# Moving the tails of two late attentions, by batch entry, beside their loops in a decoder kernel

**Profile.** The page is one execution under the profiler, slowest core; times in us unless marked ns, Lnnn a source line. Parts: engine busy times, 40 slices in busy tenths (PEclk is TensorE's granted clock), DMA queues, the critical chain, the costliest instruction groups (busy, mean ns, idle before and its releaser), DMA issues.

```text
span 484.2 us, 7494 instructions
## 1 busy us (share of the span) xinstructions
PE 426.3 (88%) x2868; PEld 270.2 (56%) x2868; DVE 304.9 (63%) x708; ACT 206.0 (43%) x267; POOL 143.4 (30%) x137
## 2 busy tenths in 40 slices
PE   5898999999999997889999878698677999987984
PEld 5675635445554565757678355344434445656874
DVE  4789976686666764316112587953697877338754
ACT  1775713333333321153324297573154445546320
POOL 3226647777777764100202100000200000005111
PEclk9989999999999999899999887999999999999998
DMA  8612000000041111600530520000000000010000
GB/s 309 262 43 66 1 1 1 1 1 1 0 173 45 45 45 41 220 9 1 115 53 18 67 35 3 2 4 0 1 0 3 2 2 1 2 35 1 1 1 22
DMA packets 8079, 19.78 MB, mean 41 GB/s; under 512 B 1958, under 2 KB 3974, under 8 KB 7526
## 3 DMA queue, kind: packets, MB, share of 16 engines
q1 hardware_dynamic: 8044, 19.30, 13.6%
HBM read 17.26 MB, written 1.15 MB: 38 GB/s over the span
## 4 chain that ended last, share of the span: by engine, by line
PE 63%; DVE 21%; issue 5%; POOL 5%; ACT 4%; DMA 1%; SPq 0%; DVEq 0%; POOLq 0%; ACTq 0%
PE ps L1377 61%; DVE ps L1174 3%; DVE mx_a L1178 2%; DVE big L987 2%; POOL big L588 2%; ACT big L767 1%; DVE ps L982 1%; PE ps L1389 1%; POOL rstd L525 1%; DVE big L1059 1%; POOL big L595 1%; PE ps L1762 1%; DMA ident<-in_ident 1%; DVE big L1336 1%; DVE big L1050 1%
## 5 line engine op out<-in xcount | busy, mean ns | idle before, releaser
L1377 PE MATMUL ps<-big,late 128*32 128x256 f32 (+4 forms) x800 | 101.0, 382 | 11.4 <-DVE mid L908 4.9
L1377 PEld LDWEIGHTS ps<-big,late 128*32 128x32 f32 (+3 forms) x800 | 38.9, 117 | 52.0 <-issue 22.0
L793 ACT ACTIVATE big<-ps 128x1024 f32<-128x1024 f32 x48 | 48.9, 1023 | 40.9 <-PE ps L1377 40.4
L1377 PE MATMUL ps<-late,big 128*128 128x128 f32 (+1 forms) x448 | 64.1, 275 | 2.5 <-DVE mx_x L1174 2.2
L523 POOL TENSOR_SCALAR vareps<-meanvar 128x4 f32<-128x4 f32 (+2 forms) x11 | 2.5, 231 | 198.3 <-DVE meanvar L885 194.6
L731 ACT ACTIVATE big<-ps 128x1024 f32<-128x1024 f32 x32 | 32.8, 1024 | 65.2 <-PE ps L1377 61.0
L1377 PEld LDWEIGHTS ps<-late,big 128*128 128x128 f32 (+1 forms) x448 | 44.7, 152 | 25.8 <-issue 21.0
L588 POOL TENSOR_TENSOR big<-big 128x512 f32<-128x512 f32 x32 | 41.0, 1282 | 28.1 <-DVE big L1059 28.1
L1174 DVE CUSTOM_DVE_ANT_0 ps<-ps,big 128x512 f32<-128x512 f32 x64 | 42.6, 719 | 10.0 <-PE ps L1377 9.9
L1059 DVE TENSOR_SCALAR big<-big 128x1024 f32<-128x1024 f32 x32 | 27.6, 864 | 33.3 <-ACT big L731 33.3
L1377 PE MATMUL ps<-ident 128*128 128x128 f32 x232 | 29.8, 290 | 5.7 <-DMA ident<-in_ident 5.7
(11 more groups left out here) (255 smaller groups left out, 691.2 us busy)
## 6 DMA issues: line engine op xcount, KB each, us to landing
attn_w<-in_w_x SPq DMA_DIRECT2D x1, 2560.0 KB, 12.9
big<-parts_kx SPq DMA_DIRECT2D x18, 128.0 KB
late<-in_w_up SPq DMA_DIRECT2D x1, 2048.0 KB, 8.5
late<-in_w_dn SPq DMA_DIRECT2D x4, 512.0 KB, 4.0
attn_w<-in_w_up SPq DMA_DIRECT2D x1, 1024.0 KB, 7.5
attn_w<-in_w_dn SPq DMA_DIRECT2D x1, 1024.0 KB, 9.5
big<-mid SPq DMA_DIRECT2D x24, 32.0 KB, 1.8
parts_kx<-ctx_r SPq DMA_DIRECT2D x1, 768.0 KB, 3.3
```

The lines of the kernel that those rows point to most:

```text
L793: nc.scalar.activation(ex1[:, n % 3, :].rearrange("p (r n) -> p r n", r=2), ps[:, 2 * (n % 2):2 * (n % 2) + 2, :], ACT.Exp, scale=scale).t ...
L1377: return nc.tensor.matmul(o, lhsT, rhs, start=start, stop=stop, skip_group_check=shared)
```

**Starting point.**

| what | us |
|---|---|
| median of 3 runs | 485.38 |
| profiled execution, its own time | 486.05 |
| profiled execution, its span | 484.2 |
| TensorE matmul busy (PE) | 426.3 (88%) |
| TensorE weight load busy (PEld) | 270.2 (56%) |
| VectorE busy (DVE) | 304.9 (63%) |
| ScalarE busy (ACT) | 206.0 (43%) |
| GpSimd busy (POOL) | 143.4 (30%) |

**Computes.**

```python
x = ln(x + ssm(x))                 # state-space block
x = ln(x + cross_attention(x, ctx))
x = ln(x + moe_top2(x))
x = ln(x + self_attention(x))      # "a": 256 keys
x = ln(x + masked_attention(x, ctx, mask))   # "x": 512 keys, mask on keys
x = ln(x + moe_top6(x))            # 32 experts of 64, top 6 by groups, plus a shared expert

# both attentions
logits = einsum('bshd,bthd->bhst', q, k)     # scaled or masked
out = einsum('bhst,bthd->bshd', softmax(logits), v) @ Wo + bo
# the last sublayer
h = square(relu(x @ up)) * combine[:, :, None]     # combine from the router
x = ln(x + (h @ down) + square(relu(x @ shared_up)) @ shared_down)
```

**Modification.**

- a: entry 0's output rows are turned at step 9, its attention product made at steps 11 and 12, its sum and norm beside steps 13 to 15. After the loop, entry 0's query product goes first and entry 1's tail follows among x's first row products.
- x's query parts: split by entry. VectorE copies the first of four head groups, GpSimd the other three (before: VectorE all four, both entries at once). Spreads go by two heads instead of four.
- x's maxima: groups of 4 heads instead of 8 (8 groups instead of 4); 18 rows ahead instead of 24; up to three rows in a step. ScalarE negates the maxima out of PSUM and GpSimd splits them; before, VectorE did both.
- Entry 0's router ends beside x's last steps. All squares are on ScalarE. The last stage's units and gates are reordered, and norms of the last sublayers are cut into statistics and scaling with gates between.
- Early: the loads `quads` of the state-space block share two semaphores instead of four, and their order is different.

```diff
-HALVES = ("post4_0", "post4_1", "post5_0", "post5_1")
+HALVES = ("post3_0", "post3_1", "post4_0", "post4_1", "post5_0", "post5_1")
...
-        AHEAD = {"a": 24, "x": 24}
+        GROUP = {"a": 8, "x": 4}
+        AHEAD = {"a": 24, "x": 18}
...
-        TURNED = {"a": (10, 14), "x": (21, 30)}
-        BESIDE = {"aT": 22, "y": 23, "xT": 26, "router": 27}
+        TURNED = {"a": 9, "x": 19}
+        BESIDE = {"a": {"aT": 11, "y": 12}, "x": {"aT": 20, "y": 21, "xT": 24, "router": 25}}
...
+        XT_AFTER, ROUTER_AFTER = 6, 7
+        SECOND = {"xT": 1, "q": 3, "parts": 5}
...
             for kind, i, q in QUADS:
+                name, turn = QUAD_SEMS[q]
+                if turn == 2:
+                    sp.wait_ge(S[name], 16 * 2 * PARTS)
...
         # GpSimd
-            root("post3")
-            pool.wait_ge(norm_out, normed_tiles("post3"))
+            def gather_fours(b, fs):
+                cols = slice(b * T, (b + 1) * T)
+                pool.wait_ge(S["x_q_parts"], PARTS * (b + 1))
+                for f in fs:
+                    for i in range(PARTS):
+                        nc.gpsimd.tensor_copy(fours[32 * i:32 * i + 32, f, cols],
+                                              parts1["qx"][32 * f:32 * f + 32, i, cols]
+                                              ).then_inc(S["x_fours_pool"], 1)
+                        pool.wait_ge(S["x_fours_pool"], PARTS * (3 * b + f - 1) + i + 1)
+            root("post3_0")
+            gather_fours(0, (1,))
+            root("post3_1")
+            gather_fours(0, (2, 3))
+            pool.wait_ge(norm_out, normed_tiles("post3_1"))
             nc.gpsimd.tensor_tensor(resid[:], x[:], rv4("bo1"), ALU.add).then_inc(S["res_ready"], 1)
+            def minus_parts(k):
+                m, done = k % 2, S["x_nm_done"]
+                src, parts = nm[0:GROUP["x"], m, :], nmp[0:GROUP["x"], m, :, :]
+                pool.wait_ge(S["x_nm_ps"], k + 1)
...
+                nc.gpsimd.tensor_copy(parts[:, 0, :], src).then_inc(done, 1)
+                pool.wait_ge(done, PARTS * k + 1)
+                link(nc.gpsimd.tensor_tensor(src, src, parts[:, 0, :], ALU.subtract))
+                nc.gpsimd.tensor_copy(parts[:, 1, :], src).then_inc(done, 1)
+                pool.wait_ge(done, PARTS * k + 2)
+                nc.gpsimd.tensor_tensor(parts[:, 2, :], src, parts[:, 1, :], ALU.subtract
+                                        ).then_inc(done, 1)
+            pool.wait_ge(S["res_ready"], 5)
+            gather_fours(1, (1, 2, 3))
+            for k in range(groups("x")):
+                minus_parts(k)
...
-            squared(0)
-            squared(1)
...
         # VectorE
-            attend("a", 1.0)
-            add_and_norm(7, "a_y_ps", 1, 4, "post3")
-            dve.wait_ge(S["qk_ps"], 7)
-            split(ps[:, 4, :], [parts1["qx"][:, i, :] for i in range(3)], cv[:, 0, :], S["x_q_parts"],
-                  0, ALU.add, v("bq"))
-            dve.wait_ge(S["x_q_parts"], PARTS)
-            gather_fours("x")
-            attend("x", 1.0 / float(np.sqrt(np.float32(DH))))
-            x_normed(1, lambda: picked(0))
-            weighed(0)
+            attend_a()
+            query_parts(0)
+            a_summed(1)
+            attend_x(1.0 / float(np.sqrt(np.float32(DH))))
             spread_weights(0)
+            x_summed(1)
+            gated(0, 1)
+            x_scaled(1)
+            for u in (2, 3):
+                gated(0, u)
             scored(1)
-            grouped(1, (1, 2, 3))
-            picked(1, (4, 5))
-            weighed(1, (6,))
-            gated(0, NU - 2)
+            grouped(1, (4, 5, 6))
+            picked(1, (7, 8))
+            weighed(1)
             spread_weights(1)
...
         # TensorE, between the loops
+                half_cols("a", 0)
+                out_rows("a", 1, (H // 4 - 1,))
+                queries(0)
+                attended_cols("a", 1)
+                attended_rows("a", 1)
+                idle_work(2, 8)
+                pe.wait_ge(S["a_o_sb"], 2 * (H // 4))
+                for n in spreads_x(-1):
+                    spread_x(n, 4 + n % 2)
...
+                for slot, bank in slots_beside("x", None):
+                    fill_slot("x", slot, bank, 1)
+                    if slot[0] == "row":
+                        for n in spreads_x(slot[1]):
+                            pe.wait_ge(S["x_spread"], n - 1)
+                            spread_x(n, 4 + n % 2)
+                        if slot[1] == SECOND["xT"]:
+                            half_cols("a", 1)
+                        if slot[1] == SECOND["q"]:
+                            queries(1)
+                logits("x", 0)
...
         # TensorE, last stage
-            weights_cols(0)
-            up1(1, 0)
+            up1(0, 3)
+            weights_all(0, 1)
+            up1(0, 4)
+            weights_all(0, 2)
+            up1(0, 5)
             down1(0, 0)
-            weights_all(0, 1)
-            for u in range(1, NU):
-                if u + 1 < NU:
-                    weights_all(0, u + 1)
+            up1(0, 6)
+            half_cols("x", 1)
+            down1(0, 1)
+            weights_all(0, 3)
+            up1(0, 7)
+            router(1)
+            weights_all(0, 4)
+            up1(0, 8)
+            for u in (2, 3):
+                down1(0, u)
+                weights_all(0, u + 3)
+            for u in range(NU):
                 up1(1, u)
-                if u == NU - 2:
+                if u + 4 < NU:
+                    down1(0, u + 4)
+                if u < 2:
+                    weights_all(0, u + 7)
+                if u == NU - 3:
                     weights_cols(1)
-                down1(0, u)
```

More of the change, by code:

```diff
@@ L353, in first_slots, with later_slots @@
             return slots
[L355 to L363, removed]
+        def later_slots(L):
+            slots, m, last = [], AHEAD[L], groups(L)
+            k = sum(kind == "max" for kind, _ in first_slots(L))
+            for n in range(B * (H // 4) * KEYS[L] // P):
+                ready = k < last and (k + 1) * row_steps(L) <= m
+                if L == "a" and ready:
+                    slots.append((n, ("max", k)))
+                rate = 3 if L == "x" and not ready else 2
+                for i in range(m, min(m + rate, last * row_steps(L))):
+                    slots.append((n, ("row", i)))
+                m += rate
+                if L == "x" and ready:
+                    slots.append((n, ("max", k)))
+                k += ready
             return slots
         def placed_slots(L):
-            later = [(n, s) for n in range(B * (H // 4) * KEYS[L] // P) for s in later_slots(L, n)]
             first = first_slots(L)
-            banks = [i % 4 for i in range(len(first) - 2)] + [6, 7]
+            banks = [FIRST_BANKS[L][i % 4] for i in range(len(first) - 2)] + [6, 7]
             return ([(None, s, bank) for s, bank in zip(first, banks)]
-                    + [(n, s, 6 + i % 2) for i, (n, s) in enumerate(later)])
+                    + [(n, s, 6 + i % 2) for i, (n, s) in enumerate(later_slots(L))])
         def slots_beside(L, n):
@@ L490, in _ @@
             stack_x(sp, 0)
-            spread_max("a")
-            spread_max("x")
+            for k in range(groups("a")):
+                spread_max("a", k)
+            for k in range(groups("x")):
+                spread_max("x", k)
             sp.wait_ge(S["x_s_ps"], B * (H // 4) * (CS // P))
@@ L624, in _ @@
+            pool.wait_ge(S["res_ready"], 5)
+            gather_fours(1, (1, 2, 3))
+            for k in range(groups("x")):
+                minus_parts(k)
+            root("post4_0")
             root("post4_1")
-            squared(0)
-            squared(1)
             root("post5_0")
@@ L789, in attend @@
[L789 to L800, removed]
-                        gate_exp(0)
@@ L802, in attend @@
[L802 to L815, removed]
+                for n in range(B * (H // 4) * KEYS["a"] // P):
+                    exp_late("a", n)
+                    if n == BESIDE["a"]["aT"] + 1:
+                        attended_cols("a", 0)
@@ new lines, in attend_x @@
+            def attend_x():
+                for n in spreads_x(-1):
+                    spread_x(n, 4 + n % 2)
+                for (kind, i), bank in slots_beside("x", None):
+                    if kind == "max":
+                        minus_max(i, bank)
+                        continue
+                    for n in spreads_x(i):
+                        spread_x(n, 4 + n % 2)
+                    if i == SECOND["xT"]:
+                        half_cols("a", 1)
+                for n in range(B * (H // 4) * KEYS["x"] // P):
+                    exp_late("x", n)
+                    for (kind, i), bank in slots_beside("x", n - 1) if n else ():
+                        if kind == "max":
+                            minus_max(i, bank)
+                    if n == BESIDE["x"]["aT"] + 1:
+                        attended_cols("x", 0)
```

(238 more changed lines are left out.)

464 lines of the change are left out of this document (189 added, 275 removed).

**Estimate beforehand.** The prediction took a chain through VectorE to bound the turn, with GpSimd the limit after the change; savings of 8.5 us (turn), 2 us (x's loop) and 5 us (last stage) sum to 15.5 us, from 485.4 to 470 us, range 460 to 481.

**Outcome.** New time over old: 0.9704, so faster.

The changed kernel took 470 us (469.85 and 470.94 us; before 485.3 us): a ratio of 0.9704, with a 95% interval of 0.965 to 0.9758. In a second set of runs it took 469.61 us against 486.23 us, 0.9667 (0.9631 to 0.9703).

A forecast was written before the change was run, and what follows sets the result against it.

The forecast's parts named there:

- VectorE's chain bounds the turn, maxima start 9 us sooner: Turn from a's loop to x's: VectorE, not TensorE, bounds it; the change starts x's row maxima 9 us sooner.
- GpSimd then becomes the limit, and keeps only 8.5 of 13 us: Turn: entry 1's nine GpSimd copies, 5.8 us, precede the first negated maxima, so about 8.5 of 13 us are kept.
- x's loop 2 us shorter: x's loop: six rows moving in add 1.3 us, three 1.05 us split waits leave VectorE; 2 us saved net.
- the last stage 5 us shorter: Last stage: early gated weights for entry 0 and entry 1's unqueued chain return 5 of 7.8 us idle.
- the sum: Whole kernel: savings of 8.5 us in the turn, 2 in x's loop and 5 in the last stage make 15.5 us.
- The way to a slower kernel: GpSimd's short copies cost 1.28 us or more, its splits delay eight groups' logits by 2 us each: 496 us; slower 0.06.

**Why the prediction was right.**

The measured cause: the 15 us came from two stretches in which TensorE had waited. Between the loops of the two attentions a and x (the turn) the time fell from 33.9 to 23.2 us, and in the last stage from 47.5 to 40.6 us. The turn fell because x's first row maximum comes 6.9 us after a's loop ends instead of 17.9. A main part of this is that attention a's tail for batch entry 0 runs beside a's loop: with that tail put back behind the loop the kernel took 476.0 us against about 470, and the first maximum came 13.6 us after the loop's end. That GpSimd makes most of the copies of x's query parts counts too, mainly by what then stands between the maxima: with the copies on VectorE the kernel took 474.35 us, and the first maximum came 7.8 us after the loop's end. What is left of the 11 us, some 3 us or more, would be the queries and their parts done by entry; that is argued, as no run put it back by itself. The second fell because entry 0's router is done inside x's loop, the units are reordered and the squares left GpSimd: with the last stage alone put back the kernel took 478.12 us, and that stage 47.4 us again.

Point by point:

- The time, forecast at 470 us, was 470 us, by terms of which some missed in opposite directions: that it was met to the microsecond is luck.
- "VectorE's chain bounds the turn, maxima start 9 us sooner": right in mechanism, measured 11.0 us sooner. Query parts now follow a's last rows at once, where 10.1 us had lain between their starts.
- "GpSimd then becomes the limit, and keeps only 8.5 of 13 us": wrong, by a size. Its nine copies took 4.03 us, not 5.8, and VectorE's maxima released the row products ahead of the first logits, with TensorE in step with it. The copies did hold back GpSimd's first split of maxima, by 0.87 us, but the split's last store landed 0.46 us ahead of the first logits; with copies of 5.8 us it would have landed some 1.3 us behind them (an estimate from these figures). Moving the copies to VectorE made the turn 5.2 us longer, part of it at a lower clock, so GpSimd did not hold it. The turn gave 10.7 us. What really ate part of the gain was VectorE: entry 1's scaling and query parts, put among the maxima, and a wait of 0.97 us used up what six fewer maxima and a split moved to GpSimd saved. The copy was sized at half of a 1.28 us operation with two inputs on 128x512; a copy of 32x256 with one input took 0.45 us. The Trainium skill (GPSIMD Engine Reference, section 4.1) puts GpSimd at about half of VectorE's speed for two inputs and near its rate for one; here a copy of this shape took 0.45 us on GpSimd and 0.23 us on VectorE (12 in 2.81 us, all on it; 0.34 us while both engines copied), so this case's copies do not bear out the second half.
- "x's loop 2 us shorter": wrong, it took 64.55 us after 64.50. The prediction counted three waits of 1.05 us for the split of a maximum; before, the loop had two (2.1 us in all), the third being 0.2 us. They did go. But TensorE's work in the loop rose from 62.1 to 63.8 us: six more row products at 0.22 us, which the prediction counted, and 14 transposes of maxima instead of 6, as the groups are halved, which it left out.
- "the last stage 5 us shorter": right in mechanism, undersized at 6.9 us. The squares were missing from that term: on GpSimd one takes 1.0 us, on ScalarE about 0.6, and with the odd ones alone put back on GpSimd the stage took 43.0 us against 40.6. The new order and entry 0's router in x's loop would be the rest, 4.3 us by difference.
- Left out of the sum: a's loop ended 1.4 us later. At full clock the loop with the tail in it took 24.6 us (in the four other kernels that keep it there), before 23.67 us: the 0.9 us are TensorE's work for the tail (23.18 us busy against 22.24). In the changed kernel's profile it took 25.26 us, 3.4 us of it at 1.2 GHz; the other 0.65 us is the clock. Work moved into a busy loop is not free.
- The way to a slower kernel, GpSimd's short operations at 1.28 us holding back each group by 2 us, did not come: a whole split took 2.3 us, against some 6.6 us between groups, and GpSimd sat idle for 3 us or more before each later one. Its terms do not give its 496 us either: 470 us with 5.7 us more for nine copies and 16 us for eight groups would be some 492 us.

The sum held because the turn and the last stage gave 4.1 us more than forecast, while x's loop and a's loop gave 3.4 us less. The shares within the turn stay partly open: the tail behind the loop cost 5 to 7 us and the copies on VectorE 3.5 to 5.3 us, at clocks that differ, and the split of the query by entry was not tried by itself.

**What to carry to other kernels.**

Where one batch entry's serial tail ends a loop that another entry still fills, run that tail beside the loop; it costs the loop the tail's matmuls (0.9 us here) and gives back the whole chain (about 5 us). Before naming an engine as the next limit, size its operations by their own form: a copy of 32x256 took 0.45 us where a two-input operation on 128x512 took 1.28, almost three times as long. And count a loop's waits and its added matmuls one by one, as a loop that is 96% busy has next to nothing to give.

**What the runs showed of the hardware.**

The granted clock of the turn, the stretch between the two attentions' loops, differs from kernel to kernel with the same instructions in it. Just behind its middle TensorE waits some 2.5 us for VectorE. Windows of that wait and of the 3.6 us behind it, first in the changed kernel, then in the one with odd squares on GpSimd, whose code up to there is the same (length, busy PE, PEld, DVE, ACT, POOL, granted clock, DMA share, GB/s).

```profile
348.80:351.30 2.50, 0.00 (x0) 0.00 (x0) 2.43 (x8) 0.60 (x1) 2.07 (x6) 1.00 0.00 0
351.36:354.96 3.60, 3.60 (x28) 2.85 (x29) 3.60 (x11) 2.71 (x5) 3.12 (x8) 1.00 0.00 1
```

```profile
349.00:351.40 2.40, 0.00 (x0) 0.00 (x0) 2.35 (x8) 0.51 (x1) 2.07 (x6) 1.00 0.00 0
351.40:355.00 3.60, 3.31 (x17) 2.59 (x19) 2.94 (x9) 1.57 (x3) 3.12 (x8) 0.64 0.00 1
```

After the same wait the clock stayed at 2.4 GHz in one and fell to 1.2 GHz for part of the stretch in the other (mean 0.64), with 28 and 17 matmuls done; the turn took 23.18 and 24.73 us. In the kernel with 24 rows ahead and in the one with the old last stage it fell there too. The changed kernel's profile has such a fall elsewhere, in a's loop: from 308.6 to 312.0 us its granted clock is 0.50, behind 3.6 us in which TensorE was busy for 1.84. So differences of about 1.5 us between variants of this kernel can be the clock, and stages are compared better than totals. The Trainium skill (TensorE: Matmul & The Clock Gate, Part 1) says that the gate's level follows how busy the engine has been of late; the wait ahead of the fall agrees, but as the same wait left the clock up in one profile, these instructions alone did not decide it.
